# A GNN kernel: a GpSimd wait on VectorE's next messages is removed from the attention stage

**Trace summary.** The page is one execution under the profiler, slowest core; times in us unless marked ns, Lnnn a source line. Parts: engine busy times, 40 slices in busy tenths (PEclk is TensorE's granted clock), DMA queues, the critical chain, the costliest instruction groups (busy, mean ns, idle before and its releaser), DMA issues. The chain is left out here.

```text
span 4774.2 us, 85187 instructions
## 1 busy us (share of the span) xinstructions
PE 3651.7 (76%) x26287; PEld 3296.1 (69%) x26294; DVE 3210.1 (67%) x8760; ACT 2101.4 (44%) x5222; POOL 2980.3 (62%) x3506
## 2 busy tenths in 40 slices
PE   5720577658888899999289889738888688868888
PEld 5620577657777688888266666538888688868888
DVE  8977587757777677777599999864444344435554
ACT  6837344434444455555166666562222122212222
POOL 0002777747775677777277777347776677757775
PEclk9965777768888899999699999868888788978888
DMA  8014678757776566565133333465666466646665
GB/s 214 28 25 108 152 184 186 184 125 157 159 156 141 134 143 143 142 142 134 35 62 64 66 64 65 110 149 130 138 133 133 104 137 135 137 100 133 137 132 112
DMA packets 1660172, 588.61 MB, mean 123 GB/s; under 512 B 1563751, under 2 KB 1590182, under 8 KB 1659498
## 3 DMA queue, kind: packets, MB, share of 16 engines
q1 hardware_dynamic: 941766, 305.00, 28.3%
q10 hardware_dynamic: 635716, 195.73, 17.5%
q0 software_dynamic: 82272, 82.81, 8.8%
HBM read 387.27 MB, written 209.21 MB: 125 GB/s over the span
## 5 line engine op out<-in xcount | busy, mean ns | idle before, releaser
L2006 POOL DMA_INDIRECT early<-node_g,src_w x1173 | 1112.4, 948 | 433.6 <-issue 356.6
L2223 POOL DMA_INDIRECT early<-node_g,src_w x782 | 760.8, 973 | 294.8 <-issue 248.3
L1122 POOL DMA_INDIRECT fscat<-node_g,early x392 | 371.2, 947 | 166.2 <-issue 120.2
L2690 POOL TENSOR_SCALAR faS<-node_id,edge_id 128x128 f32<-128x128 f32 x560 | 338.6, 625 | 106.1 <-POOLq L1290 93.7
L2267 PE MATMUL bank<-l0S,l0msg 128*128 128x128 f32 x1568 | 271.9, 353 | 165.1 <-issue 73.4
L1223 ACT ACTIVATE fslz<-bank 128x264 f32<-128x264 f32 x784 | 305.0, 393 | 201.2 <-PE bank L1174 152.6
L2267 PEld LDWEIGHTS bank<-l0S,l0msg 128*128 128x128 f32 x1568 | 262.3, 265 | 171.6 <-issue 149.1
L2582 PEld LDWEIGHTS bank<-early,faS 128*128 128x128 f32 x1568 | 301.8, 196 | 94.1 <-issue 54.0
L2582 PE MATMUL bank<-early,faS 128*128 128x256 f32 x1568 | 364.4, 391 | 0.0
L1276 DVE TENSOR_TENSOR fslz<-fslz,bank 128x1848 f32<-128x1848 f32 x112 | 232.9, 2079 | 149.8 <-ACT fslz L1223 142.7
L2048 PE MATMUL bank<-l3S,l3msg 128*128 128x128 f32 x1568 | 233.1, 318 | 117.0 <-issue 62.5
(11 more groups left out here) (415 smaller groups left out, 10119.7 us busy)
## 6 DMA issues: line engine op xcount, KB each, us to landing
edge_h<-early SPq DMA_DIRECT2D x280, 224.0 KB
node_g<-amax ACTq DMA_DIRECT2D x224, 224.0 KB
early<-edge_h SPq DMA_DIRECT2D x168, 256.0 KB
early<-node_g,src_w POOLq DMA_INDIRECT x1955
l0msg<-edge_a ACTq DMA_DIRECT2D x56, 256.0 KB
l0msg<-edge_h SPq DMA_DIRECT2D x56, 256.0 KB
l1msg<-edge_h SPq DMA_DIRECT2D x56, 256.0 KB
early<-dst_rows SPq DMA_DIRECT2D x56, 256.0 KB
```

The lines of the kernel that those rows point to most:

```text
L1122: pool.indirect_dma_start(out=cat[:, s, t, lo:lo + F], out_offset=None, in_=node_g, in_offset=bass.IndirectOffsetOnAxis(ap=src_i[:, col], ...
L2006: pool.indirect_dma_start(out=ring[:, n % RING, t, :], out_offset=None, in_=table_in, in_offset=bass.IndirectOffsetOnAxis(ap=src_w[:, n * ...
L2223: pool.indirect_dma_start(out=ring[:, n % RING, t, :], out_offset=None, in_=table_in, in_offset=bass.IndirectOffsetOnAxis(ap=src_w[:, n * ...
L2690: ins = g.tensor_scalar(S[:, s, k, :], node_id[:, :], edge_id[:, at:at + 1], None, ALU.is_equal)
```

**Old kernel.**

- median of 3 runs: 4772.67 us (4770.43 to 4775.77)
- the profiled execution: 4775.77 us, its span 4774.2 us
- attention stage: about 2358 to 3035 us of the span
- VectorE busy, 2380 to 3020 us: 583.00 of 640 us
- TensorE busy, same stretch: 574.45 us, granted clock 0.93 to 0.96
- ScalarE busy, same stretch: 428.36 us
- GpSimd busy, same stretch: 464.99 us

**Reference program.**

```python
m = jax.nn.leaky_relu(x_l[src] + x_r[dst] + e_emb, NEG_SLOPE)
alpha = jnp.einsum('ehf,hf->eh', m, att)
amax = jax.ops.segment_max(alpha, dst, num_segments=n)
ex = jnp.exp(alpha - amax[dst])
denom = jax.ops.segment_sum(ex, dst, num_segments=n)
alpha = ex / (denom[dst] + SM_EPS)
out = jax.ops.segment_sum(x_l[src] * alpha[..., None], dst, num_segments=n)
out = out.mean(axis=1) + bias
```

**Change tried.** In `own_rest(n)` GpSimd waited for three things: the node's own features, the coefficients `cc` (`c_ok`), and the messages of the next step (`M_ok`). The third wait is removed. Nothing reads a value of `M_ok` there; the operation behind it is the same.

```diff
                         pool.wait_ge(own_in[s], 16 * (n // 2 + 1))
                         pool.wait_ge(c_ok, n + 1)
-                        if n + 1 < NS:
-                            pool.wait_ge(M_ok, n + 2)
                         k = HS - ACT_TILES
                         g.tensor_tensor(mine[:, ACT_TILES:HS, :, :], own[:, s, ACT_TILES:HS, :].unsqueeze(2).to_broadcast((P, k, HEADS, F)),
                                         cc[:, 1, ACT_TILES:HS, :].unsqueeze(3).to_broadcast((P, k, HEADS, F)), ALU.mult).then_inc(mine_p, 1)
```

**Estimate beforehand.** The prediction took VectorE to set the pace in the attention stage: 4772.7 us before, plus 70 for delayed messages, less 10 given back, made 4833 us. It predicted 4831 us, range 4788 to 4850.

**After the run.** Change in run time: +0.9%.

The changed kernel takes 4822.6 us (median of 4 runs, 4818.01 to 4824.52) against 4773.57 us before (median of 4 runs). The ratio is 1.009, with a 95% interval of 1.0077 to 1.0102: 49.0 us slower. Its profiled execution took 4808.98 us, its span 4807.4 us. Nine more executions of it took 4807.21 to 4816.26 us; they and the profiled one don't enter the median, so the size of the slowdown is known to about 10 us only; that it is slower shows in every execution.

The account below looks back on a forecast made before the run.

Parts of the forecast that it names:

- The wait was off the path; VectorE set the pace.: Attention stage: removing GpSimd's wait before its product, 139.4 us, takes nothing off the path that sets the end.
- The product goes ahead of the messages operation: Attention stage, each step: GpSimd's 1.47 us product holds up VectorE's messages operation by 1.47 - 0.19 = 1.28 us.
- one meeting of a 0.3 us operation: Trace before: GpSimd's L2705, begun inside VectorE's first matrices, took 0.70 us and cost VectorE about 0.12 us.
- All 55 steps are hit, 70 us in all.: Attention stage: the messages operation loses 1.28 us in each of 55 steps, 70 us, all on VectorE's path.
- About 10 us come back: Attention stage: some waits ahead of scaling and a few tenths of GpSimd's small meetings with VectorE return, about 10 us.
- the 17.0 us of idle time ahead of the scaling: VectorE's idle time before its 28 scaling operations, 53 steps; some returns since ScalarE's and TensorE's work is then ready.
- The rival, that VectorE's queued messages always win.: Attention stage: the product runs where it did, small collisions go, 4765 us; no separate chance given, faster had 0.08.
- 58 as the likeliest case: Whole kernel: the single predicted time, 4831 us, set against 4772.7 us before; slower had a chance of 0.78.

**Why the prediction was right, and where its sum was off.**

The main cause, shown by the runs: without its wait for the messages, GpSimd's product (`own_rest`) of 1.47 us is asked for during VectorE's first matrices, is held until they end, and then goes ahead of VectorE's messages operation, which takes 3.56 us where 2.285 us is its median before. VectorE sets the pace of this stage, and from the end of the messages to the end of the scaling its steps are unchanged. So 49 steps at 1.275 us, and one step in which the first matrices lost 1.3 us, give 64 us. With the product replaced by a write of the same output at the same moment the kernel took 4756.9 us against 4822.6 us, a difference of 65.7 us (the kernel before took 4773.6 and 4774.0 us beside them). In the profiled executions 18.5 us of it are paid back: 15.3 us in VectorE's small operations for the coefficients, and 3.2 us in meetings of the first matrices and messages with GpSimd's small operations, which hardly happen any more. That leaves 45 us; the stage grew by 46.4 us, and the kernel is 49.0 us slower by the medians.

The groups of the kernel before that show the part paid back, 2390 to 3020 us:

```profile
L2750 DVE TENSOR_SCALAR early<-early 128x28 f32<-128x28 f32 x53 | 22.9, 432 | 4.1
...
L2751 DVE TENSOR_SCALAR early<-early 128x28 f32<-128x28 f32 x53 | 16.3, 307 | 0.0
...
L2761 DVE TENSOR_TENSOR early<-early 128x56 f32<-128x56 f32 x53 | 14.6, 275 | 4.3 <-issue 0.4
```

and the same three operations in the changed kernel, with line numbers 2 lower:

```profile
L2748 DVE TENSOR_SCALAR early<-early 128x28 f32<-128x28 f32 x50 | 12.6, 253 | 3.8
...
L2759 DVE TENSOR_TENSOR early<-early 128x56 f32<-128x56 f32 x50 | 11.0, 220 | 4.1 <-issue 0.4
...
L2749 DVE TENSOR_SCALAR early<-early 128x28 f32<-128x28 f32 x50 | 9.3, 186 | 0.0
```

Point by point:

- *The wait was off the path; VectorE set the pace.* Right. GpSimd's idle time before the product was halved, from 139.4 to 70.6 us, and nothing was gained by it directly: VectorE spent 45.0 us between the messages and the scaling in 53 steps both before and after.
- *The product goes ahead of the messages operation and costs it its own length less 0.19 us, 1.28 us.* Right: 1.275 us measured. The 0.19 us was read from one meeting of a 0.3 us operation, a thin base. It held again when only one of the three tiles was made early, a product of 0.61 us, which cost 0.415 us.
- *All 55 steps are hit, 70 us in all.* Mis-sized: 50 are. At the start of the stage GpSimd is behind, and its operations fall inside the messages operation or after it; there GpSimd is the one that waits (2.16 us for a 0.3 us operation). Five steps at 1.28 us are 6 us too much.
- *About 10 us come back, from the waits ahead of the scaling and from small meetings.* Mis-sized: the waits gave nothing, the small operations and their meetings 18.5 us, 15.3 us of it in the coefficients. I had read the 17.0 us of idle time ahead of the scaling as waits that earlier results of the other engines could fill. They are 0.32 us a step, and 0.29 us stands there in 48 of 56 steps of the kernel before and in 47 of the changed one, under the name of issue, TensorE or ScalarE alike: the same in both, so nothing that earlier results of other engines could shorten. What the small operations would give was underrated: three operations of VectorE's coefficients averaged 432, 307 and 275 ns before and 253, 186 and 220 ns after. (Their records overlap in part; the whole part of the step shrank by 0.29 us.) Two meetings of the kernel before show what they ran beside:

```profile
2706.64 0.31 POOL L2705 TENSOR_TENSOR fatail<-farest,fatail 128x64 bf16<-128x64 f32 x1
2706.64 0.37 DVE L2761 TENSOR_TENSOR early<-early 128x56 f32<-128x56 f32 x1
...
2711.44 5.86 POOL L2690 TENSOR_SCALAR faS<-node_id,edge_id 128x128 f32<-128x128 f32 x10
...
2716.70 0.43 DVE L2750 TENSOR_SCALAR early<-early 128x28 f32<-128x28 f32 x1
```

  The end of the coefficients, L2761, takes 217 ns where nothing of GpSimd's is recorded beside it. Beside GpSimd's last small operation L2705 it has a median of 370 ns. That meeting happens in 28 of 56 steps of the kernel before and in one of the changed kernel. GpSimd's matrices L2690 lay beside L2750 in 55 steps before and in 11 after; L2750 had a median of 440 ns beside them before, and takes 179 to 180 ns where nothing of GpSimd's is beside it. In the changed kernel VectorE comes to its coefficients later against GpSimd, whose matrices are then over or nearly so. That it is these matrices that lengthened the two one-input operations is read from such rows; no run isolated it.
- *The rival, that VectorE's queued messages always win.* It did not happen in any of the 50 steps. The order in which they ask decided instead: with the product made to wait for the first matrices, and so asked for 0.25 us after the messages operation had begun, the kernel took 4769.8 us against 4774.0 us before; the messages kept 2.29 us and the product was held until they were over.

The Trainium skill, "SBUF — State Buffer", section "Who interferes with whom", says that a VectorE instruction with two SBUF inputs contends with a GpSimd instruction that reads SBUF, and not with one that only writes it. By that rule the write that stood in for the product should have cost nothing, and the trace agrees: messages of 2.28 us beside it, against 3.56 us beside the product. The same section says "Issue order, not op shape, decides who blocks." The trace agrees here too: the messages take 2.29 us when they have begun ahead of the product, and 3.56 us when the product asks ahead of them.

Sum as measured in the profiled executions: 64 us lost and 18.5 us won back make 45 us; predicted were 70 and 10, which make 60, and 58 as the likeliest case. So the loss was put 6 us too high and the gain 8.5 us too low. The medians differ by 49.0 us. The last few us are open: with the nine executions of 4807.21 to 4816.26 us beside the median of before, 4773.57 us, it would be 34 to 43 us.

**What to carry to other kernels.**

A wait on an engine with time to spare can be what keeps the pacing engine free. Before removing one, list which operations the other engine will then meet: if VectorE's read two SBUF inputs and GpSimd's reads SBUF, nearly the whole length of GpSimd's operation was added here to VectorE's next such operation (1.275 of 1.47 us). A short operation that already meets the same partner now and then shows in the trace who goes first and what it costs. Here it was enough to let GpSimd ask just after VectorE's long operation had begun (4769.8 us): then GpSimd is held and VectorE is not, as long as what VectorE does next doesn't read two SBUF inputs. In the changed kernel with VectorE's first matrices moved behind its messages that next operation does, and the kernel took 4821.4 us.

**What the runs showed of the hardware.**

- A GpSimd operation that has been held gets its turn before VectorE's next two-input operation, although that one stands next in VectorE's queue: the messages take 3.56 us where the product waited through the first matrices, and the first matrices 1.96 us where it waited through the messages. VectorE's batch-norm statistics, one SBUF input, took 0.61 to 0.63 us in the kernels with either order, also while the held product ran.
- The cost to VectorE was GpSimd's length less about 0.19 us at three sizes: 0.31 us cost about 0.12, 0.61 us cost 0.415, and 1.47 us cost 1.275.
- A GpSimd write of the same 128 x 768 values took 0.74 us and cost VectorE nothing: the messages stayed at 2.28 to 2.29 us in 50 of 56 steps.
